# Relative attention: the projections of the next batches stand in the scoring phase, one piece per chunk

## The chip, the core and the metric

The kernel runs on one core of one Trainium2 chip. The metric is the device time of one execution in microseconds (us); lower is better. Beside the times there is one execution taken by the hardware profiler, with every instruction of the core's engines: TensorE (PE, and PEld for its weight loads), VectorE (DVE), ScalarE (ACT), GpSimd (POOL), and SyncE (SP), which here only issues DMAs.

## The reference, cut to what matters

Four blocks follow each other: causal attention, a ternary feed-forward, attention with relative positions, and a mixture of experts. The change touches the third alone. It computes, for 16 batches of 256 tokens with 16 heads of 16 dimensions:

```python
qh = (q @ Wq.T + bq).reshape(B, Sq, H, d).transpose(0, 2, 1, 3)      # q is the normalised x
kh = (k @ Wk.T + bk).reshape(B, Sk, H, d).transpose(0, 2, 1, 3)      # k and v come from ctx
vh = (v @ Wv.T + bv).reshape(B, Sk, H, d).transpose(0, 2, 1, 3)
qk = jnp.einsum('bhqd,bhkd->bhqk', qh, kh)
q_rk = jnp.einsum('bhqd,qkd->bhqk', qh, r_k)                          # r_k: a row of a table per key - query
attn = jax.nn.softmax((qk + q_rk) / scale, axis=-1)
w1 = jnp.einsum('bhqk,bhkd->bhqd', attn, vh)
w2 = jnp.einsum('bhqk,qkd->bhqd', attn, r_v)
out = (w1 + w2).transpose(0, 2, 1, 3).reshape(B, Sq, E) @ Wo.T + bo
```

## The kernel before

`relative_attention` takes the batches in four rounds of four batches. A round has four **turns**, one for each quarter (64) of the queries, so there are 16 turns, and `run` calls `step(h, ...)` with h from -1 to 16. In turn h three things run together on each engine, in an order written out by hand: the *front* of turn h+1 (its scores), the *back* of turn h (softmax and weighted sums), and the *tail* of turn h-1 (division by the sum, output projection, residual, store).

On PE a turn has three phases, one after the other:

- The **placing phase**, 16 chunks (line 1522): chunk c computes the relative scores of turn h+1 (line 1535), which ACT copies out of PSUM in 12 chunks (line 1406) and DVE in 4 (line 1295). Beside it PE spreads the row maxima of turn h (line 1546), DVE adds them to the scores (`take_shift`, line 1286) and ACT takes the exponential (line 1393).
- The **scoring phase**, 16 chunks (line 1554): the scores of queries with keys (line 1566), which DVE adds to the relative ones (line 1316), and the weighted sums of turn h (line 1588). A chunk's scores use one of two PSUM banks, so PE waits in chunk c for the addition of chunk c-2.
- The **offsets phase** (line 1619): the weighted sums over offsets (line 1613), between them the turned maxima over keys (DVE line 1326, PE line 1602, DVE line 1333), which give the row maxima.

The offset sums are copied (line 1432), moved by 16 small DMAs on SP's queue (line 1125) and added by POOL (line 1176); only then can PE start the tail. In the first two turns of a round (t is 0 or 1, `late` is 0) the tail stands in the placing phase: turned sums at chunks 8 and 9 (line 1506), turned rows at chunk 11 (line 1511), output product at chunk 14 (line 1518), and then DVE's last addition (line 1281). In the other two turns it stands in the scoring phase.

The projections of the next round's batches run in the turns where `project_next` holds: the first two turns of the first three rounds, h = 0, 1, 4, 5, 8 and 9, two batches (a pair u) in each. A pair is 18 pieces, which the code calls fills, f = 0 to 17, nine for each batch: two turn ctx (CT) and two turn x (XT), each two PE transposes (line 1461) and an ACT copy (line 1367); four are matmuls for queries and keys (QK, line 1470), each followed by ACT's high part (line 1374), DVE's remainder (line 1244), and with the next piece ACT's middle part (line 1359) and POOL's low part (line 1154); one is the values (V, line 1476), which DVE adds up (line 1250). Before the x of a batch is turned, DVE normalises it (`normalise`, lines 1220 to 1229), with a power on POOL (`invert`, line 1148) in its midst; f = 0 and f = 9 start that. SP writes the six parts of each batch to DRAM (`pack_parts`) when they are done.

`fill_at(c)` says which piece stands in which chunk: f = 0 to 13 in the placing phase, in chunks 2 to 15, and f = 14 to 17 in the scoring phase, in chunks 0, 2, 4 and 6. On PE a piece is the last thing of a placing chunk and the first of a scoring chunk. On DVE `project` is the last thing in a placing chunk and stands before the addition in a scoring chunk. At the start of a round (t = 0) POOL copies the new values to their place (line 1172) once the weighted sums of the turn before are done; before the change that copy stands behind `invert(u, 0)` in POOL's order.

## Time and profile before

| | us |
|---|---|
| median of 3 runs | 2313.06 |
| lowest, highest | 2312.68, 2321.97 |
| profiled execution, device time | 2309.97 |
| its span, first to last instruction | 2308.1 |
| relative attention in it, first placing to last offset sum | 709 to 1600 |
| placing + scoring phase of turns 0, 1, 4, 5, 8, 9 (with projections) | 47.1, 50.6, 53.4, 50.8, 51.6, 52.8 |
| placing phase of turns 12, 13 (tail, no projections) | 25.7, 24.7 |
| scoring phase of turns 12, 13 | 11.9, 11.9 |
| offsets phase | 12.2 in most turns |

The table's phases are from PE's first placing matmul (line 1535) to its first score (line 1566), from there to the first offset sum (line 1613), and from there to the next turn's first placing matmul. The profiled execution is 3.1 us below the median of the runs.

### The profile page before, as it was taken

How to read it: one execution, taken by the hardware profiler on the slowest of the kernel's cores; microseconds unless marked ns; L12 is line 12 of the kernel's file. 1: busy time of each engine (PE TensorE's matmuls, PEld its weight loads, DVE VectorE, ACT ScalarE, POOL GpSimd, SP SyncE). 2: the span in 40 equal slices, each digit the busy share in tenths (PEclk: the TensorE clock that was granted, in tenths of full speed). 3: DMA queues.
4: the chain of work that ended last, by engine and by line, in shares of the span. 5: the costliest groups of instructions: out<-in, count | busy, mean ns of one | idle time of the engine just before them, and what ended most of it. 6: DMA issues, size and time to landing. Idle time of an engine off the chain costs nothing. (4 is left out here: it accounts for less than half of the span.)

```text
span 2308.1 us, 52796 instructions
## 1 busy us (share of the span) xinstructions
PE 1738.1 (75%) x22308; PEld 1329.5 (58%) x22308; DVE 1258.5 (55%) x2416; ACT 793.1 (34%) x1420; POOL 656.3 (28%) x594
## 2 busy tenths in 40 slices
PE   5999999379564889888889887795566576677665
PEld 3777776268543667666667665674344354455443
DVE  5766666267332768666776677684477521111113
ACT  2555554133131443344334433342165411111110
POOL 2121211067420110021011101101000078888882
PEclk9999999689875788778878877787677589988896
DMA  6787875213245123322322232101122156565567
GB/s 139 151 153 139 145 139 96 78 64 101 62 133 110 47 75 57 66 66 74 66 60 70 67 76 42 43 21 29 61 71 81 45 143 129 116 135 121 124 123 237
DMA packets 224844, 216.79 MB, mean 94 GB/s; under 512 B 62724, under 2 KB 200430, under 8 KB 224096
## 3 DMA queue, kind: packets, MB, share of 16 engines
q1 hardware_dynamic: 194080, 179.01, 32.9%
q0 software_dynamic: 24576, 27.05, 6.9%
q10 hardware_dynamic: 5952, 7.35, 0.9%
q8 instruction: 177, 2.90, 0.5%
q14 instruction: 59, 0.48, 0.1%
HBM read 147.08 MB, written 72.45 MB: 95 GB/s over the span
## 5 line engine op out<-in xcount | busy, mean ns | idle before, releaser
L2128 DVE TENSOR_TENSOR e_hT<-e_sil,e_ps_gu 128x256 f32<-128x256 f32 x64 | 26.9, 421 | 323.4 <-ACT e_sil L2150 323.4
L1316 DVE TENSOR_TENSOR r_score<-r_ps_s,r_score 128x512 f32<-128x512 f32 x256 | 172.2, 689 | 47.1 <-PE r_ps_s L1566 42.9
L2157 ACT ACTIVATE e_y<-e_ps_y,k_rows 128x256 f32<-128x256 f32 x128 | 53.7, 471 | 323.3 <-DMA base_scratch<-e_y,k_token 162.4
L1535 PE MATMUL r_ps_s<-r_q,r_rk 96*128 96x64 bf16 x2048 | 148.6, 236 | 20.3 <-DMA r_q<-parts_scratch 13.0
L1176 POOL TENSOR_TENSOR r_avT<-r_avT,r_w 128x1024 f32<-128x1024 f32 x16 | 37.7, 2355 | 439.4 <-DMA r_w<-r_w_raw 439.4
L2092 POOL DMA_INDIRECT k_rows<-rows_w_scratch,k_token x128 | 135.0, 1055 | 90.7 <-issue 90.4
L1286 DVE TENSOR_TENSOR r_score<-r_score,r_ps_t 128x1024 f32<-128x1024 f32 x128 | 154.2, 1215 | 10.6 <-PE r_ps_t L1546 9.9
L332 DVE TENSOR_REDUCE a_row_max<-a_ps_max 128x2 f32<-128x512 f32 (+1 forms) x192 | 130.3, 685 | 53.1 <-PE a_ps_max L482 28.7
L1535 PEld LDWEIGHTS r_ps_s<-r_q,r_rk 96*128 96x128 bf16 x2048 | 128.0, 120 | 48.1 <-issue 20.3
L1406 ACT ACTIVATE r_score<-r_ps_s 128x512 f32<-128x512 f32 x192 | 111.5, 601 | 113.0 <-PE r_ps_s L1535 111.8
L1566 PE MATMUL r_ps_s<-r_q,r_k 96*128 96x64 bf16 x2048 | 115.0, 203 | 46.3 <-DMA r_k<-parts_scratch 32.1
L1393 ACT ACTIVATE r_score<-r_score 128x1024 f32<-128x1024 f32 x128 | 136.1, 1063 | 29.9 <-DVE r_score L1286 28.6
L424 ACT ACTIVATE a_p<-a_ps_exp 128x512 f32<-128x512 f32 x192 | 111.7, 595 | 86.8 <-PE a_ps_exp L503 61.5
L2193 PE MATMUL e_ps_last<-e_wd,e_h_last 128*64 128x256 f32 x128 | 43.2, 422 | 120.6 <-DVE e_h_last L2129 119.0
L1566 PEld LDWEIGHTS r_ps_s<-r_q,r_k 96*128 96x128 bf16 x2048 | 84.7, 103 | 78.4 <-DMA r_k<-parts_scratch 33.0
L1588 PE MATMUL r_ps_b<-r_score,r_v_all 128*32 128x64 f32 x4096 | 118.2, 238 | 0.0
L1613 PE MATMUL r_ps_b<-r_score,r_rv 128*32 128x64 f32 x4096 | 104.5, 244 | 12.0 <-issue 12.0
L2106 POOL DMA_INDIRECT base_scratch<-e_y,k_token x64 | 102.4, 1600 | 20.7 <-issue 19.0
L1333 DVE TENSOR_REDUCE r_row_max<-r_ps_t 128x4 f32<-128x512 f32 x128 | 88.3, 690 | 36.1 <-PE r_ps_t L1602 35.4
L2106 POOL DMA_INDIRECT slots_in_scratch<-e_y,k_token x64 | 102.4, 1600 | 19.5 <-issue 19.2
L1613 PEld LDWEIGHTS r_ps_b<-r_score,r_rv 128*32 128x32 f32 x4096 | 78.3, 115 | 39.5 <-issue 39.5
L694 POOL TENSOR_TENSOR f_h_lo<-f_h,f_h_hi 128x512 fp32r<-128x512 f32 x64 | 88.7, 1391 | 34.2 <-DVE f_h_hi L765 34.2
(299 smaller groups left out, 4163.4 us busy)
## 6 DMA issues: line engine op xcount, KB each, us to landing
a_q<-parts_scratch SPq DMA_DIRECT2D x96, 128.0 KB, 4.2
a_k<-parts_scratch SPq DMA_DIRECT2D x96, 128.0 KB, 7.0
r_q<-parts_scratch SPq DMA_DIRECT2D x96, 128.0 KB, 3.1
e_wg<-in_L_ffn_expert_wg SPq DMA_DIRECT2D x64, 128.0 KB, 2.4
e_wu<-in_L_ffn_expert_wu SPq DMA_DIRECT2D x64, 128.0 KB, 3.1
e_wd<-in_L_ffn_expert_wd SPq DMA_DIRECT2D x64, 128.0 KB, 3.4
r_k<-parts_scratch SPq DMA_DIRECT2D x4, 1536.0 KB, 14.3
rows_w_scratch<-m_row SPq DMA_DIRECT2D x8, 640.0 KB, 3.2
```

What stands on the lines that cost most here:

```text
L332: dve.tensor_reduce(row_max[:, t, h0:h0 + n], ps_max[s % 2][:].rearrange("p (h k) -> p h k", h=n), AX.X, ALU.max).then_inc(maxed, 1)
L424: act.activation(out.rearrange("p h q -> p (h q)"), ps_exp[c % 2][:], ACT.Exp).then_inc(expd, 1)
L1286: dve.tensor_tensor(part, part, bcast(ps_t[m % 2][:], NT), ALU.add).then_inc(shifted, 1)
L1316: dve.tensor_tensor(part, ps_s[c % 2][:].rearrange("p (c e q) -> p c q e", c=4, e=2), part, ALU.add).then_inc(added, 1)
L1393: act.activation(part, part, ACT.Exp, scale=float(DH) ** -0.5).then_inc(expd, 1)
L1406: act.activation(by_query[1 - par][:, c // 8, :, q0:q0 + 8, :], ps_s[c % 2][:].rearrange("p (q c e) -> p c q e", c=HC, e=2), ACT.Copy).the ...
L1535: ins = pe.matmul(ps_s[c % 2][:, n * BH:(n + 1) * BH], rk6[:, j:j + P], q_now[:, :, q, :], start=True, stop=True)
L1566: ins = pe.matmul(ps_s[c % 2][:, n * CQ:(n + 1) * CQ], k6[:, h0 + n, k * P:(k + 1) * P], q_now[:, (h0 + n) // 2, :, n % 2], start=True, st ...
L1588: ins = pe.matmul(ps_b[g // 8][32 * j:32 * j + 32, (g % 8) * CQ:(g % 8 + 1) * CQ], v_all[:, first:first + 32], by_query[par][:, k, hd // 2 ...
L1613: ins = pe.matmul(out, rv[:, m * DH:m * DH + 32], by_query[par][:, k, :, q, :], start=(k == 0), stop=(k == NT - 1), skip_group_check=True, ...
L2092: pool.indirect_dma_start(out=rows[u][:, c, :], out_offset=None, in_=rows_w, in_offset=bass.IndirectOffsetOnAxis(ap=token[:, e * C + c:e * ...
L2106: pool.indirect_dma_start(out=sums[e % 2], out_offset=bass.IndirectOffsetOnAxis(ap=token[:, e * C + c:e * C + c + 1], axis=0), in_=y[e % 2 ...
```

## The change

Two pieces, f = 0 and 1, now stand in the last two placing chunks, and f = 2 to 17 in the 16 scoring chunks, one in each. In POOL's order `invert(u, 0)` now stands behind the copy of the values and the tail. In SP's order the tail's rows are written before the second batch of the pair is loaded, and all twelve part writes come after that.

```diff
+        EARLY = 2
+
         def fill_at(c):
-            if c < CH:
-                return c - 2 if c >= 2 else None
-            return CH - 2 + (c - CH) // 2 if c % 2 == 0 and c < CH + 8 else None
+            if c < CH - EARLY:
+                return None
+            return c - (CH - EARLY)
...
+            def write_rows(h):
+                sp.wait_ge(out_ready, START + h + 1)
+                for s in range(NS):
+                    sp.dma_start(o_rows[h // 4, h % 4, s], halves[s]).then_inc(out_written, 16)
...
+                if tail and t < NP:
+                    write_rows(h - 1)
                 if project_next:
                     load(u, 1)
-                    for k in range(2):
-                        pack_parts(u, 0, k)
-                if tail:
-                    sp.wait_ge(out_ready, START + (h - 1) + 1)
                     for s in range(NS):
-                        sp.dma_start(o_rows[(h - 1) // 4, (h - 1) % 4, s], halves[s]).then_inc(out_written, 16)
-                if project_next:
-                    for k in range(2):
-                        pack_parts(u, 1, k)
+                        for k in range(2):
+                            pack_parts(u, s, k)
+                if tail and t >= NP:
+                    write_rows(h - 1)
...
             def step(h, front, back, tail, project_next):
                 i, t = divmod(h, 4)
                 u = NP * (i + 1) + t
-                if project_next:
-                    invert(u, 0)
                 if t == 0 and back:
...
                 if project_next:
+                    invert(u, 0)
                     take_low(u, 0)
                     invert(u, 1)
...
-                    if project_next and c >= 2:
+                    if project_next and fill_at(c) is not None:
                         project(u, fill_at(c))
...
                 if project_next:
-                    for f in range(CH - 2, FILLS):
+                    for f in range(EARLY, FILLS):
                         project(u, f, h + 1)
```

What stands in a row now, at three places. A row is a line of the kernel, an operation, what is written and read, and its size; the lines of the changed kernel stand 3 to 4 further down.

PE in turn 1, from the tail's output product (chunk 14 of the placing phase) on, before:

```order
L1518 MATMUL r_ps_b<-r_wo,r_att 128x256 x4
L1461 MATMUL r_ps_proj<-r_ident,r_x_in 128x128 x2
L1535 MATMUL r_ps_s<-r_q_0,r_rk 128x64 x8
L1546 MATMUL r_ps_t<-r_shift,r_pick_row 128x128 x4
L1470 MATMUL r_ps_proj<-r_xT,r_wq_dh 128x256 x4
L1566 MATMUL r_ps_s<-r_q_0,r_k 128x64 x8
L1588 MATMUL r_ps_b<-r_score,r_v_all 32x64 x8
L1566 MATMUL r_ps_s<-r_q_0,r_k 128x64 x8
L1588 MATMUL r_ps_b<-r_score,r_v_all 32x64 x8
L1470 MATMUL r_ps_proj<-r_cT,r_wk_dh 128x256 x2
```

and now:

```order
L1522 MATMUL r_ps_b<-r_wo,r_att 128x256 x4
L1465 MATMUL r_ps_proj<-r_ident,r_ctx_in 128x128 x2
L1539 MATMUL r_ps_s<-r_q_0,r_rk 128x64 x8
L1550 MATMUL r_ps_t<-r_shift,r_pick_row 128x128 x4
L1465 MATMUL r_ps_proj<-r_ident,r_ctx_in 128x128 x2
L1465 MATMUL r_ps_proj<-r_ident,r_x_in 128x128 x2
L1570 MATMUL r_ps_s<-r_q_0,r_k 128x64 x8
L1592 MATMUL r_ps_b<-r_score,r_v_all 32x64 x8
L1465 MATMUL r_ps_proj<-r_ident,r_x_in 128x128 x2
L1570 MATMUL r_ps_s<-r_q_0,r_k 128x64 x8
L1592 MATMUL r_ps_b<-r_score,r_v_all 32x64 x8
L1474 MATMUL r_ps_proj<-r_xT,r_wq_dh 128x256 x2
```

At this place the pair's first piece now stands where its twelfth stood, and the turned x stands ahead of the first scores.

DVE in turn 1, from the tail's last addition (written to r_x_out) on, before:

```order
L1281 TENSOR_TENSOR r_x_out<-r_x_out,r_ps_b 128x512
L1244 SCALAR_TENSOR_TENSOR r_rest<-r_ps_proj,r_bq,r_q_hi 128x256
L1286 TENSOR_TENSOR r_score<-r_score,r_ps_t 128x2x512
L1244 SCALAR_TENSOR_TENSOR r_rest<-r_ps_proj,r_bq,r_q_hi 128x256
L1316 TENSOR_TENSOR r_score<-r_ps_s,r_score 128x512 x2
```

and now:

```order
L1285 TENSOR_TENSOR r_x_out<-r_x_out,r_ps_b 128x512
L1224 BN_STATS r_stats<-r_x_in 128x6 x2
L1228 BN_AGGR r_moments<-r_stats 128x2 x2
L1230 TENSOR_SCALAR r_moments<-r_moments 128x2
L1233 TENSOR_SCALAR r_x_in<-r_x_in,r_moments,r_rstd 128x256 x2
L1290 TENSOR_TENSOR r_score<-r_score,r_ps_t 128x2x512
L1320 TENSOR_TENSOR r_score<-r_ps_s,r_score 128x512 x2
```

The normalisation of the pair's first batch moved here from chunk 2, between the tail's last addition and the eighth `take_shift`.

POOL from the last two tails of round 0 into turn 4, before:

```order
L1176 TENSOR_TENSOR r_avT<-r_avT,r_w 128x1024
L1179 TENSOR_TENSOR r_x_out<-r_x_out,r_bo 128x512
L1148 TENSOR_TENSOR r_rstd<-r_moments,r_neg_half 128x2
L1172 COPY r_v_all<-r_v_new 128x128x16
L1176 TENSOR_TENSOR r_avT<-r_avT,r_w 128x1024
```

and now:

```order
L1179 TENSOR_TENSOR r_avT<-r_avT,r_w 128x1024
L1182 TENSOR_TENSOR r_x_out<-r_x_out,r_bo 128x512
L1175 COPY r_v_all<-r_v_new 128x128x16
L1179 TENSOR_TENSOR r_avT<-r_avT,r_w 128x1024
L1182 TENSOR_TENSOR r_x_out<-r_x_out,r_bo 128x512
L1153 TENSOR_TENSOR r_rstd<-r_moments,r_neg_half 128x2
```

The copy of the values no longer stands behind the power of turn 4's normalisation.

## Rows read from the trace of the kernel before

**Rows 1.** Busy time by stretch (us, each engine, clock): placing plus scoring, turns 0, 1, 4, 5, 8, 9

```profile
760.10:807.20 47.10, 41.52 (x609) 32.58 (x612) 32.09 (x54) 24.25 (x45) 8.85 (x11) 0.78 0.17 46
819.40:870.00 50.60, 43.57 (x630) 34.80 (x632) 32.71 (x59) 25.23 (x46) 10.55 (x12) 0.87 0.33 85
978.80:1032.20 53.40, 46.83 (x627) 37.16 (x630) 34.36 (x59) 25.03 (x46) 12.45 (x13) 0.78 0.30 80
1044.40:1095.20 50.80, 43.79 (x630) 34.90 (x632) 32.70 (x59) 25.24 (x46) 10.57 (x12) 0.87 0.32 84
1203.90:1255.50 51.60, 44.22 (x627) 35.14 (x630) 34.22 (x59) 25.31 (x46) 12.47 (x13) 0.83 0.32 83
1267.70:1320.50 52.80, 46.25 (x634) 36.64 (x636) 32.74 (x59) 25.30 (x46) 10.55 (x12) 0.81 0.31 81
```

**Rows 2.** The same view: placing, turns 2, 12, 13, then scoring, turn 13

```profile
882.20:895.20 13.00, 12.12 (x162) 9.75 (x162) 11.24 (x13) 11.59 (x18) 0.67 (x1) 0.67 0.13 30
1431.10:1456.80 25.70, 18.39 (x181) 14.94 (x180) 13.29 (x18) 12.40 (x19) 3.60 (x2) 0.60 0.20 52
1480.90:1505.60 24.70, 16.48 (x181) 13.67 (x180) 13.21 (x18) 12.24 (x19) 3.60 (x2) 0.65 0.20 54
1505.60:1517.50 11.90, 11.41 (x386) 9.03 (x387) 11.42 (x18) 3.04 (x4) 0.00 (x0) 1.00 0.11 26
```

**Rows 3.** Timeline, turn 13: PE's wait ahead of the tail (start, length, engine, line)

```profile
1495.40 1.11 PE L1506 MATMUL r_ps_b<-r_ident,r_avT 128*128 128x128 f32 x4 [7.61 <-POOL r_avT L1176]
```

**Rows 4.** Timeline, end of turn 13's placing phase, on DVE and ACT

```profile
1504.98 0.69 DVE L1281 TENSOR_TENSOR r_x_out<-r_x_out,r_ps_b 128x512 f32<-128x512 f32 x1 [1.20 <-PE r_ps_b L1518]
...
1505.77 1.22 DVE L1286 TENSOR_TENSOR r_score<-r_score,r_ps_t 128x1024 f32<-128x1024 f32 x1
1505.93 1.05 ACT L1393 ACTIVATE r_score<-r_score 128x1024 f32<-128x1024 f32 x1
```

**Rows 5.** Timeline, turn 5: a piece that turns ctx, and first and last of a normalisation

```profile
1067.29 0.44 PE L1461 MATMUL r_ps_proj<-r_ident,r_ctx_in 128*128 128x128 f32 x2 [1.06 <-DMA r_ctx_in<-in_ctx]
...
1067.96 0.75 DVE L1220 BATCH_NORM_STATS2 r_stats<-r_x_in 128x6 f32<-128x256 f32 x2 [2.37 <-DMA r_x_in<-x_scratch]
...
1070.12 0.74 DVE L1229 TENSOR_SCALAR r_x_in<-r_x_in,r_moments,r_rstd 128x256 f32<-128x256 f32 x2 [0.82 <-POOL r_rstd L1148]
```

**Rows 6.** Timeline, turn 5's scoring phase: a key piece, its ACT and DVE steps, a value piece

```profile
1083.87 1.13 PE L1470 MATMUL r_ps_proj<-r_cT,r_wk_dh 128*128 128x256 f32 x4
...
1084.83 0.40 PE L1566 MATMUL r_ps_s<-r_q,r_k 96*128 96x64 bf16 x8
1085.04 0.47 ACT L1374 ACTIVATE r_k_hi<-r_ps_proj,r_bk 128x256 bf16<-128x256 f32 x1 [1.22 <-PE r_ps_proj L1470]
...
1085.54 0.48 DVE L1244 SCALAR_TENSOR_TENSOR r_rest<-r_ps_proj,r_bk,r_k_hi 128x256 f32<-128x256 f32 x1 [0.98 <-ACT r_k_hi L1374]
...
1085.94 1.28 DVE L1316 TENSOR_TENSOR r_score<-r_ps_s,r_score 128x512 f32<-128x512 f32 x2
...
1086.25 1.99 PE L1476 MATMUL r_ps_proj<-r_wv_he,r_cT 128*128 128x256 f32 x8
```

**Rows 7.** Busy time by stretch: scoring phase of turns 4 and 5

```profile
1012.30:1032.20 19.90, 17.79 (x399) 13.74 (x401) 13.43 (x22) 4.53 (x9) 2.80 (x4) 0.83 0.18 46
1077.80:1095.20 17.40, 15.29 (x401) 11.97 (x403) 13.34 (x22) 4.54 (x9) 2.82 (x4) 1.00 0.22 55
```

**Rows 8.** The same view: offsets phase of turns 3 and 11

```profile
966.60:978.80 12.20, 11.19 (x307) 8.34 (x295) 10.73 (x17) 1.83 (x3) 0.00 (x0) 1.00 0.01 4
1416.00:1431.10 15.10, 12.53 (x307) 9.24 (x297) 12.57 (x17) 1.84 (x3) 1.90 (x1) 0.89 0.03 8
```

**Rows 9.** Timeline, start of turn 11's offsets phase: POOL's copy and DVE's maxima

```profile
1416.43 1.90 POOL L1172 COPY r_v_all<-r_v_new 128x2048 f32<-128x2048 f32 x1 [14.90 <-issue]
1416.63 2.25 DVE L1326 TENSOR_TENSOR r_cT<-r_score 128x512 f32<-128x512 f32 x1
1418.81 0.68 DVE L1326 TENSOR_TENSOR r_xT<-r_score 128x512 f32<-128x512 f32 x1
```

More of the change, by code:

```diff
@@ L1411, in step @@
                         copy_rows()
-                    if project_next and c >= 2:
+                    if project_next and fill_at(c) is not None:
                         project(u, fill_at(c), h + 1)
@@ L1551, in step @@
                         take_tail(c)
-                    if project_next and c >= 2:
+                    if project_next and fill_at(c) is not None:
                         project(u, fill_at(c), h - 1 if tail else None)
```

## The prediction

> **What bounds the kernel now.** Only the six turns with projections change (0, 1, 4, 5, 8 and 9), so I read relative attention by turns and phases, and took a turn's bound from the engine that waits last in it. First the busy times by stretch: placing and scoring phase together take 47.1 us in turn 0, which has no tail, and 50.6, 53.4, 50.8, 51.6 and 52.8 us in turns 1, 4, 5, 8 and 9 [rows 1]. In none of them is an engine busy throughout: in turn 5 PE is busy 43.8 of 50.8 us, DVE 32.7, ACT 25.2. So these phases are chains of waits with PE as the fullest link.
>
> Then the same view for turns that do the same work without projections. Turn 2 has neither projections nor a tail in its placing phase and needs 13.0 us for it; turns 12 and 13 have the tail there and need 25.7 and 24.7 us [rows 2]. The timeline says why: PE waits 7.6 us for POOL's addition of the moved offset sums before it can turn them [rows 3], and then the tail's chain runs to the end of the phase. Before the change, this wait is filled with pieces of the projection. The scoring phase is the opposite: without pieces it lasts 11.9 us, PE is busy 11.4 of them and DVE 11.4 [rows 2]. **So the change takes work out of a phase that holds an idle stretch of nearly 8 us in five of the six turns, and puts it into one where PE has none.**
>
> **The placing phase after the change.** The twelve pieces f = 2 to 13 leave it. What is left is the phase of turns 12 and 13: the tail still waits for the DMAs of the offset sums, which come after the end of the turn before, whatever the projections do. I take 25.7 us where a round starts (turns 4 and 8, as turn 12), 24.7 us for the second turn of a round (1, 5, 9, as turn 13), and 13.0 us for turn 0, as turn 2 [rows 2]. The two pieces that stay in chunks 14 and 15 are four PE transposes, 0.44 us for two [rows 5]; PE then waits for DVE anyway (next), so they cost nothing here. Without that cover they would cost 0.9 us a turn.
>
> **The start of the scoring phase.** Its first piece turns x, and so PE waits for the normalisation, with the first scores behind it on PE. DVE starts the normalisation after the tail's last addition, which ends at 1505.67 in turn 13, the moment at which the scoring phase now starts [rows 4]. One normalisation lasts from 1067.96 to 1070.86, 2.9 us, the wait for POOL's power included [rows 5]. Behind it on DVE stand the eighth `take_shift` (1.22 us), behind that on ACT the eighth exponential (1.05 us) [rows 4], and behind that the two copies of the turned x. They have 128x256 elements like ACT's step of 0.47 us in [rows 6], so 0.94 us. The first query piece needs both copies: 2.9 + 1.22 + 1.05 + 0.94 = 6.1 us, with a few releases some 6.2 us, after the phase's start, and in that time PE does two chunks and two pieces of small work.
>
> **The other 14 chunks.** A chunk without a piece is 11.9 / 16 = 0.74 us [rows 2], so 10.4 us. A query or key piece delays the chunk's scores by 1084.83 - 1083.87 = 0.96 us; the value piece lasts 1.99 us [rows 6]. Eight and two of them give 7.7 + 4.0 us, the four turning pieces of the second batch 4 x 0.44 = 1.8 us [rows 5]. Does DVE keep up? In a piece's chunk its remainder starts 1085.54 - 1083.87 = 1.67 us after the piece, and the addition 0.40 us after that, with 0.64 us for one addition [rows 6]. The next chunk but one needs that addition, and it is 2 x (0.96 + 0.74) = 3.4 us later: yes, so PE is the bound. The second normalisation does show. It begins when DVE has added the values (0.64 us, an addition of the same size) and the scores behind them, 1.3 us after the value piece, and ends at 4.2 us. PE meanwhile has one chunk, then two turning pieces and their chunks, 3 x 0.74 + 2 x 0.44 = 3.1 us. It stands 1.1 us, and some 0.2 us more for the addition behind it, 1.3 us in all. Sum: 10.4 + 7.7 + 4.0 + 1.8 + 1.3 = 25.2 us. **A scoring phase with pieces is 6.2 + 25.2 = 31.4 us.**
>
> **The sum by turns.** Turns 1, 5, 9: 3 x (24.7 + 31.4) = 168.3 us, against 50.6 + 50.8 + 52.8 = 154.2: +14.1. Turns 4 and 8: 2 x (25.7 + 31.4) = 114.2 against 105.0: +9.2. Turn 0: 13.0 + 31.4 = 44.4 against 47.1: -2.7. Together +20.6 us.
>
> **POOL's order.** At the start of a round the copy of the values stood behind the power of turn 4's (8's) normalisation, so it ran in the placing phase. Now nothing holds it back but the weighted sums of the turn before, as at turn 12: there it ran at the very start of turn 11's offsets phase, and DVE's first maximum took 2.25 us instead of 0.68 [rows 9]. That phase lasted 15.1 us at a granted clock of 0.89, against 12.2 us at 1.00 in turn 3 [rows 8]. I expect turns 3 and 7 to become like turn 11: 2 x 2.9 = +5.8 us. The bounds are 0 (if the copy falls beside an instruction that it does not disturb) and 5.8; I take the upper, because the place is the same as turn 11's. For turn 0 the copy moves into the stretch ahead of the turns, where DVE has nothing that waits.
> By the Trainium skill (SBUF — State Buffer, Who interferes with whom) a DVE instruction with two inputs in SBUF and a GpSimd instruction that reads SBUF lock each other out for a whole instruction. That alone would give the 1.6 us by which the maximum was longer, 3.2 us in both turns; the trace has 2.9 a turn, since PE's clock fell after it waited, and the sum goes by the trace.
>
> **The clock.** In turn 5 the scoring phase had the clock at 1.00 and took 17.4 us, in turn 4 at 0.83 and took 19.9 us [rows 7], with the same instructions: PE fell to its low level (1.2 of 2.4 GHz) within the phase. After the change every one of the six phases begins with some 6 us in which PE does little, behind a placing phase at 0.60 to 0.67 [rows 2]. No row shows that sequence; the bounds by the nearest rows are 0 and 2.5 us a turn, and I take the middle, 1.25, as turns 4 and 5 differ in nothing else: 6 x 1.25 = +7.5 us.
> The Trainium skill (TensorE: Matmul & The Clock Gate, HAM oscillation) says that recurring idle gaps make every burst behind them start slow. By that rule it would be the upper bound each time, +15 instead of +7.5 us.
>
> **SP.** Its DMAs are the same. The rows of the tail are written when its last addition is done, at the scoring phase's start; the load of the second batch behind that, issued once the fourth piece is done, is needed some 10 us later. The part writes end early in the offsets phase, and the offset sums' DMAs that they share the queue with start at its end, 12.2 us later. I cost that at nothing; without that cover it would be the tail's wait.
>
> **Total.** 20.6 + 5.8 + 7.5 = +33.9 us. From the profiled execution's 2309.97 us this gives 2344; the median of the runs is 3.1 us higher, so 2347 us. The bounds of the unknown terms make it 2313 + 20.6 = 2334 to 2313 + 41.4 = 2354.
>
> **The rivals.** The sum can be turned around: with the copy's 5.8 us the change costs nothing if a scoring phase with pieces takes 27.0 us (6 x 27.0 + 138.5 = 306.3 - 5.8, where 138.5 us are the six placing phases). Below 25.1 us the kernel is faster by over 0.5%, above 28.9 us slower by that much; 0.5% (11.6 us) is about what a measurement of this kernel can tell from no change.
> - *Faster or even: the scoring phase becomes as dense as PE allows.* Place: its start. If the two waits for the normalisations did not show, it would be 16 x 0.74 + 7.7 + 4.0 + 6 x 0.44 = 26.2 us: -10.6 us, 2302, or 2308 with the copy. For it: PE is the fullest engine, and a transposing piece starts its scores earlier than its 0.44 us says. Half a us less in a phase is 3 us in the kernel, so it reaches some 2296. Against it: the normalisation stands behind the tail's last addition in DVE's order, and that addition ends where the phase begins. It decides where the first query piece starts less than 1.8 us into the phase. Chance 0.10.
> - *About the same: only the first normalisation is hidden.* Then 31.4 - 2.9 = 28.5 us a phase and no clock loss: +9 us, 2322. For it: the part of PE that waits in chunk 14 for the product gives DVE room, if the product is late; against it the same order. Chance 0.12.
> - *Much slower: the clock stays low through the scoring phase.* PE's 23.9 us of work in the 14 chunks would double: 6 x 23.9 = +143 us more, some 2490. Turn 2's placing phase ran at 0.67 with PE busy 12.1 of 13.0 us [rows 2]; against it, the scoring phase of turn 4 was back at an average of 0.83. Chance 0.04.
> - That the moved pieces do not move is out: the rows of the order show them in their new places.
>
> **How the numbers follow.** The forecast, with its bounds and some 10 us on either side for what the sum rounds, has 0.74. The range is 2318 to 2368: it takes in the second rival, and leaves out the first, the third and the forecast's outer ends, together 0.2. Chances: faster by over 0.5% 0.06 (half of the first rival), within 0.5% 0.16 (the other half and most of the second), slower 0.78.
>
> **What would show it.** In the changed profile: placing phases of about 25 us with PE idle 7 to 8 us before the tail, and 13 us in turn 0; scoring phases of 31 to 34 us in six turns; in each a wait of PE for line 1233 (x normalised) of 2 to 3 us at its start and 1 us in chunk 9; ACT's copies of x behind the eighth exponential; DVE's first maximum at 2 us and an offsets phase of 15 us in turns 3 and 7. The prediction falls if the placing phases are shorter than 24 us in the tail turns, or if the scoring phases take under 29 us.

## The result, and the profile after

The changed kernel takes 2357.18 us, the median of three runs (2352.85 to 2357.28), against 2313.06 before: a ratio of 1.0169, with a 95% interval of 1.0144 to 1.0194. It is slower, as forecast, and 10 us slower than the 2347 us predicted. The profiled execution has a span of 2355.4 us, 47.3 more than before. Taken once more beside the kernel before on another occasion, the ratio was 1.0156 (1.0121 to 1.0192).

The first view is the busy time by stretch, placing and scoring phase together, for turns 0, 1, 4, 5, 8 and 9 of the kernel after, as in [rows 1]. Columns: length, then busy us and instructions of PE, PEld, DVE, ACT and POOL, then PE's granted clock, DMA share, GB/s.

```profile
762.10:807.50 45.40, 41.83 (x613) 33.02 (x615) 30.31 (x53) 24.69 (x45) 7.01 (x10) 0.74 0.16 43
820.00:878.30 58.30, 45.91 (x634) 36.68 (x636) 32.30 (x58) 25.66 (x46) 10.62 (x12) 0.77 0.26 70
988.50:1045.60 57.10, 46.01 (x629) 36.84 (x632) 32.32 (x58) 25.68 (x46) 10.61 (x12) 0.76 0.26 71
1058.20:1117.30 59.10, 46.39 (x629) 37.14 (x632) 32.17 (x58) 25.67 (x46) 10.62 (x12) 0.77 0.26 69
1229.60:1288.00 58.40, 47.32 (x629) 37.80 (x632) 32.24 (x58) 25.66 (x46) 10.62 (x12) 0.74 0.25 69
1300.60:1359.70 59.10, 46.91 (x629) 37.56 (x632) 32.25 (x58) 25.66 (x46) 10.63 (x12) 0.74 0.26 68
```

Together 337.4 us, against 306.3 in [rows 1]: 31.1 of the 47.3 us are here. Turn 0, which has no tail, is 1.7 us shorter; each of the others is 4 to 8 us longer.

The same view for turn 5 alone, now by its placing phase, its scoring phase, and within the latter the first 6.0 us and the 5.0 us behind the second normalisation:

```profile
1058.20:1087.40 29.20, 18.27 (x188) 14.97 (x188) 15.57 (x26) 14.28 (x22) 4.31 (x3) 0.69 0.27 72
1087.40:1117.30 29.90, 28.12 (x443) 22.17 (x445) 16.60 (x33) 11.40 (x24) 6.31 (x9) 0.85 0.25 65
1087.40:1093.40 6.00, 6.00 (x80) 4.65 (x79) 2.50 (x5) 2.21 (x5) 0.00 (x0) 0.53 0.30 90
...
1106.40:1111.40 5.00, 5.00 (x72) 3.84 (x70) 1.77 (x3) 1.54 (x4) 0.73 (x1) 0.66 0.00 0
```

In the scoring phase PE is busy 28.1 of 29.9 us: it looks dense. But in its first 6 us PE works at a granted clock of 0.53, almost wholly at the lower of its two levels (1.2 of 2.4 GHz), and in 5 us later at 0.66. At half the clock the same work takes PE longer: in the first experiment below, the same phase at a clock of 1.00 has PE busy for 24.3 us.

The timeline of turn 5, from the wait for the tail to the second query piece, and at the second batch (start, length, engine, line; in brackets the idle time before and what ended it):

```profile
1072.31 1.12 PE L1510 MATMUL r_ps_b<-r_ident,r_avT 128*128 128x128 f32 x4 [7.23 <-POOL r_avT L1179]
...
1083.34 0.69 DVE L1285 TENSOR_TENSOR r_x_out<-r_x_out,r_ps_b 128x512 f32<-128x512 f32 x1 [3.15 <-PE r_ps_b L1522]
...
1083.94 0.74 DVE L1224 BATCH_NORM_STATS2 r_stats<-r_x_in 128x6 f32<-128x256 f32 x2
...
1086.11 0.74 DVE L1233 TENSOR_SCALAR r_x_in<-r_x_in,r_moments,r_rstd 128x256 f32<-128x256 f32 x2 [0.82 <-POOL r_rstd L1153]
1086.76 1.22 DVE L1290 TENSOR_TENSOR r_score<-r_score,r_ps_t 128x1024 f32<-128x1024 f32 x1
1086.90 0.69 PE L1465 MATMUL r_ps_proj<-r_ident,r_x_in 128*128 128x128 f32 x2 [2.23 <-DVE r_x_in L1233]
...
1088.01 1.06 ACT L1397 ACTIVATE r_score<-r_score 128x1024 f32<-128x1024 f32 x1 [2.18 <-DVE r_score L1290]
...
1088.97 0.67 ACT L1371 ACTIVATE r_xT<-r_ps_proj 128x256 f32<-128x256 f32 x2
...
1089.57 0.66 PE L1592 MATMUL r_ps_b<-r_score,r_v_all 128*32 128x64 f32 x16
...
1090.16 2.08 PE L1474 MATMUL r_ps_proj<-r_xT,r_wq_dh 128*128 128x256 f32 x4
...
1093.15 1.13 PE L1474 MATMUL r_ps_proj<-r_xT,r_wq_dh 128*128 128x256 f32 x4
...
1104.36 0.44 PE L1465 MATMUL r_ps_proj<-r_ident,r_x_in 128*128 128x128 f32 x2 [1.61 <-DVE r_x_in L1233]
...
1106.65 2.04 PE L1474 MATMUL r_ps_proj<-r_xT,r_wq_dh 128*128 128x256 f32 x4
...
1111.54 1.13 PE L1474 MATMUL r_ps_proj<-r_cT,r_wk_dh 128*128 128x256 f32 x4
```

The chain of [rows 4 to 6] stands there link by link: tail's last addition, normalisation, shift, exponential, two copies, first query piece, 6.13 us from the end of the addition (1084.03) to 1090.16. The last 0.5 us of it are PE's own: the copies end at 1089.64, and PE, which waits for nothing in front of the query piece, is still at its weighted sums. PE's wait for the tail, 7.23 us, stands empty now, as the 7.61 us of turn 13 did in [rows 3]. And the first query piece itself lasts 2.08 us, against 1.13 for the key piece in [rows 6]: that is the clock.

The offsets phases of turns 3 and 7, and of turn 0 for those that follow a scoring phase with pieces; then DVE's first maxima beside POOL's copy in turn 7:

```profile
974.70:988.50 13.80, 11.23 (x307) 8.36 (x295) 12.32 (x17) 1.84 (x3) 1.90 (x1) 1.00 0.02 4
1213.50:1229.60 16.10, 13.54 (x303) 10.06 (x291) 12.48 (x17) 1.84 (x3) 1.90 (x1) 0.79 0.01 3
807.50:820.00 12.50, 11.13 (x303) 8.30 (x291) 11.05 (x18) 1.83 (x3) 0.00 (x0) 1.00 0.08 22
```

```profile
1213.83 1.90 POOL L1175 COPY r_v_all<-r_v_new 128x2048 f32<-128x2048 f32 x1 [14.62 <-issue]
1214.04 2.25 DVE L1330 TENSOR_TENSOR r_cT<-r_score 128x512 f32<-128x512 f32 x1
1216.21 0.68 DVE L1330 TENSOR_TENSOR r_xT<-r_score 128x512 f32<-128x512 f32 x1
```

POOL's busy time shows where the copy is: 1.90 us in turns 3 and 7, where [rows 8] has 0.00 for turn 3. The maximum took 2.25 us, just as in [rows 9].

### The profile page after: what moved, and what is told of

Its sections match the earlier page's. It is cut to its first block and busy times, and to the rows that moved or that the text cites. A ratio compares the mean times of both kernels' runs of the same rounds, so it can differ in the third digit from the quotient of the medians.

```text
span 2355.4 us, 52796 instructions
## 1 busy us (share of the span) xinstructions
PE 1762.2 (75%) x22308; PEld 1349.8 (57%) x22308; DVE 1256.7 (53%) x2416; ACT 795.7 (34%) x1420; POOL 656.6 (28%) x594
## 5 line engine op out<-in xcount | busy, mean ns | idle before, releaser
L1539 PE MATMUL r_ps_s<-r_q,r_rk 96*128 96x64 bf16 x2048 | 143.5, 236 | 23.1 <-DMA r_q<-parts_scratch 12.7
L1539 PEld LDWEIGHTS r_ps_s<-r_q,r_rk 96*128 96x128 bf16 x2048 | 122.0, 121 | 49.6 <-ACT r_score L1410 24.8
L1397 ACT ACTIVATE r_score<-r_score 128x1024 f32<-128x1024 f32 x128 | 136.5, 1067 | 19.2 <-DVE r_score L1290 17.9
L1570 PEld LDWEIGHTS r_ps_s<-r_q,r_k 96*128 96x128 bf16 x2048 | 95.4, 106 | 67.3 <-DMA r_k<-parts_scratch 32.4
L2110 POOL DMA_INDIRECT slots_in_scratch<-e_y,k_token x64 | 102.4, 1600 | 19.5 <-issue 18.9
```

The lines of the kernel that those rows point to most:

```text
L1397: act.activation(part, part, ACT.Exp, scale=float(DH) ** -0.5).then_inc(expd, 1)
L1539: ins = pe.matmul(ps_s[c % 2][:, n * BH:(n + 1) * BH], rk6[:, j:j + P], q_now[:, :, q, :], start=True, stop=True)
L1570: ins = pe.matmul(ps_s[c % 2][:, n * CQ:(n + 1) * CQ], k6[:, h0 + n, k * P:(k + 1) * P], q_now[:, (h0 + n) // 2, :, n % 2], start=True, st ...
L2110: pool.indirect_dma_start(out=sums[e % 2], out_offset=bass.IndirectOffsetOnAxis(ap=token[:, e * C + c:e * C + c + 1], axis=0), in_=y[e % 2 ...
```

## The experiments

The theory: the change costs what it does because the scoring phase now starts with a chain behind the tail, which stops PE, and because PE's clock falls behind each stop; POOL's copy adds some 6 us. The rival: the phase is simply too full, and PE's added work is the cost. Phase lengths below are from the first matmuls of the phases in each trace, as in the tables above; "the six" are turns 0, 1, 4, 5, 8 and 9.

### The first normalisation early

On POOL, and then on DVE (`in_step` is true for the pieces in the placing chunks of a turn):

```diff
+                if project_next:
+                    invert(u, 0)
                 if tail:
...
                 if project_next:
-                    invert(u, 0)
                     take_low(u, 0)
```

```diff
-                if f in (0, NORM_1):
+                if f == NORM_1 or (f == 0 and not in_step):
                     normalise(u, f // NORM_1)
...
+                    if project_next and c == 6:
+                        normalise(u, 0)
```

> The changed kernel, but DVE normalises the pair's first x in chunk 6 of the placing phase, and POOL's power for it stands behind the copy of the values and ahead of the tail's addition; nothing else moves. Theory (the first query piece waits for tail, normalisation, eighth shift, eighth exponential and two copies in a row): the 2.9 us of the normalisation leave the chain, the first query piece starts some 3.2 us after the scoring phase instead of 6.1, the six scoring phases last about 27 us instead of 29.9, and the whole is 6 x 2.9 = 17 us shorter: 2340 us, 1.012 of the kernel before; up to 8 us less still if PE's clock falls less. Rival (PE has so much work in the phase that the normalisation hides in it): 2357, phases of 29.9 us as now.

Measured: 1.0109 (1.0070 to 1.0149). Turn 5, by stretch (placing, scoring) and on the timeline (tail's last addition, first two query pieces, and the first query and first key piece of the second batch):

```profile
1054.30:1079.80 25.50, 17.25 (x188) 14.39 (x188) 15.40 (x26) 13.30 (x21) 4.31 (x3) 0.67 0.27 73
1079.80:1106.70 26.90, 24.30 (x444) 19.39 (x445) 16.73 (x33) 12.38 (x26) 6.33 (x9) 1.00 0.31 82
```

```profile
1078.40 0.69 DVE L1286 TENSOR_TENSOR r_x_out<-r_x_out,r_ps_b 128x512 f32<-128x512 f32 x1 [1.21 <-PE r_ps_b L1525]
...
1082.44 1.13 PE L1477 MATMUL r_ps_proj<-r_xT,r_wq_dh 128*128 128x256 f32 x4 [0.43 <-ACT r_xT L1374]
...
1084.11 1.13 PE L1477 MATMUL r_ps_proj<-r_xT,r_wq_dh 128*128 128x256 f32 x4
...
1097.62 1.13 PE L1477 MATMUL r_ps_proj<-r_xT,r_wq_dh 128*128 128x256 f32 x4
...
1100.97 1.13 PE L1477 MATMUL r_ps_proj<-r_cT,r_wk_dh 128*128 128x256 f32 x4
```

From the end of the addition (1079.09) to the first query piece it is 3.35 us now, 2.8 less: the normalisation's price, to 0.1 us. In five turns the scoring phase lasts 26.9 us at a clock of 1.00; the six take 306.6 us in this trace, as before the change. The rival falls: the same pieces in the same chunks, and the 31 us are gone in this trace. Some 14 of them are the chain (2.8 us in each of the five tail turns), 14 the clock (2.7 to 2.9 us from the first query piece to the end of the phase), and 3 lie ahead of the tail's last addition. Yet the times did not fall so far, so the kernel was taken again.

> The same kernel as the first experiment once more, with more rounds, since its traced execution (placing and scoring of the six turns 306.6 us, as many as the 306.3 of the kernel before) and the median of its times (22 us above the kernel before) say two things. If the trace speaks for the kernel, 0.4% above the kernel before, some 1.002 to 1.005: what is left is POOL's copy and the later value addition. If the clock of many executions falls in phases in which it did not fall in the trace, 1.010 to 1.012 again.

Measured: 1.0059 (1.0039 to 1.0079). The two intervals overlap between 1.0070 and 1.0079; the second reaches into the first guess (1.002 to 1.005) and leaves out the other (1.010 to 1.012), and its middle is in neither. The second trace says why one trace was not enough. Its scoring phases of turns 4 and 5, and 6 us of turn 4 behind the second normalisation:

```profile
1014.20:1043.90 29.70, 27.11 (x448) 21.41 (x449) 16.85 (x33) 12.34 (x26) 6.32 (x9) 0.89 0.28 73
1083.20:1110.10 26.90, 24.29 (x444) 19.40 (x445) 16.72 (x33) 12.36 (x26) 6.33 (x9) 1.00 0.32 82
...
1032.00:1038.00 6.00, 6.00 (x81) 4.63 (x79) 1.77 (x3) 1.81 (x4) 0.73 (x1) 0.60 0.00 0
```

The second normalisation stops PE in every such turn; behind it the clock fell in turn 4 and did not in turn 5. The fall in turn 4 costs 2.8 us, and how many there are differs between executions: scoring phases of over 28 us stand in turn 0 alone in the first trace and in turns 0, 1, 4 and 8 in the second, where the six take 321.7 us, 15.4 more than before the change. So the early normalisation brings back all of the 31 us in one trace and half of them in the other.

### Filling the stops

```diff
+                if warm is not None and f == QK - 2:
+                    pe.wait_ge(shifted, warm)
...
+                        if n == 0 and warm is not None:
+                            for _ in range(5 if s == 0 else 4):
+                                pe.matmul(ps_t[0][:, 0:S], wq_dh[:, 0, 0:P], wk_dh[:, 0, :], start=True, stop=True)
                         if n == 0:
                             pe.wait_ge(xn_ready, START + u * 4 + s * 2 + NT)
...
+                    if n == 0 and s == 0 and warm is not None:
+                        for _ in range(3):
+                            pe.matmul(ps_t[0][:, 0:S], wq_dh[:, 0, 0:P], wk_dh[:, 0, :], start=True, stop=True)
                     if n == 0:
                         pe.wait_ge(inputs_copied, START + u * 8 + s * 4 + 4)
```

> The changed kernel with matmuls added that nobody reads (PE, one half of a query piece each): five ahead of the first turned x, three ahead of the first query piece, four ahead of the second batch's turned x, all at places where PE waits now. Theory (PE's clock falls since it waits at these places, and the scores and pieces behind them pay for it): the granted clock of the scoring phases rises from 0.85 to over 0.93 and the whole is 7 to 15 us shorter: 2342 to 2350. Rival (the low clock lies beside waits and costs little): the clock rises but the time stays, 2355 to 2360; second rival (the clock falls for a reason before the phase): clock and time stay, or the time grows by up to 10 us for the added work, 2357 to 2367.

Measured: 1.0152 (1.0110 to 1.0193), 2350.3 us. Turn 5, placing and scoring phase:

```profile
1059.50:1088.20 28.70, 21.26 (x197) 17.28 (x197) 15.42 (x26) 14.28 (x22) 4.31 (x3) 0.64 0.28 74
1088.20:1115.50 27.30, 27.23 (x462) 22.10 (x463) 16.77 (x33) 11.39 (x24) 6.34 (x9) 1.00 0.26 70
```

All six scoring phases last 27.26 us at a clock of 1.00, with more work in them than the 29.9 us of the changed kernel had: seven of the twelve extra matmuls lie in the phase, and it ends 2.6 us sooner. The loss to the clock is real. The time doesn't show it: its interval holds the changed kernel's 1.0156 to 1.0169 too, so the traces carry the verdict here. The placing phases are 6.6 us longer in all than in the trace after. In turn 0 (1.8 us of it) the five matmuls ahead of the first turned x may be the cause; in the tail turns the extra time lies ahead of the tail's last addition, where nothing was added: 25.6 to 26.7 us to it, as in the second trace of the changed kernel (the last experiment, 25.6 to 26.4), against 23.8 to 26.0 in the first.

### POOL's copy, late, and alone

```diff
-                if t == 0 and back:
-
-                    pool.wait_ge(v_ready, START + NB * i + NB)
-                    pool.wait_ge(av_done, START + 2 * h)
-                    pool.sem_inc(tick, 1)
-                    pool.tensor_copy(v1[:, :, :, 0:DH], v_new[:]).then_inc(v_placed, 1)
                 if tail:
...
+                if t == 0 and back:
+
+                    pool.wait_ge(v_ready, START + NB * i + NB)
+                    pool.wait_ge(av_done, START + 2 * h)
+                    pool.sem_inc(tick, 1)
+                    pool.tensor_copy(v1[:, :, :, 0:DH], v_new[:]).then_inc(v_placed, 1)
                 if project_next:
                     invert(u, 0)
```

> The changed kernel, but POOL copies the values behind the tail's two additions instead of at the start of the offsets phase of the turn before. Theory (the copy holds up DVE's first maximum, and what PE waits there lowers its clock): the offsets phases of turns 3, 7 and 11 go from 13.8, 16.1 and 16.2 us to some 12.4, so about 9 us less: 2348, 1.0150 of the kernel before; turn 3 and 7 alone are 5.5 of it. Rival (these phases are long for another reason, such as the DMAs of the keys): 2357, and DVE's first maximum still takes over 2 us.

Measured: 1.0150 (1.0113 to 1.0188). Turn 7's offsets phase:

```profile
1212.80:1225.00 12.20, 11.19 (x307) 8.35 (x295) 10.73 (x17) 1.84 (x3) 0.00 (x0) 1.00 0.04 8
```

Turns 3, 7 and 11 all take 12.21 us, DVE's first maximum 0.69, and the block of relative attention is 8.8 us shorter than in the trace after: as expected. The ratio too is the one expected, but its interval holds the changed kernel's own ratios, so it is the trace that shows the gain. The reverse, in the kernel before:

```diff
-                if project_next:
-                    invert(u, 0)
                 if t == 0 and back:
...
                     pool.tensor_copy(v1[:, :, :, 0:DH], v_new[:]).then_inc(v_placed, 1)
+                if project_next:
+                    invert(u, 0)
                 if tail:
```

> The kernel before with one part of the change alone: POOL's copy of the values stands ahead of the power of the first normalisation, all pieces stand where they stood. Theory: the copy runs at the start of turn 3's and turn 7's offsets phase, these take 13.8 and 16.2 us instead of 12.2, and the whole is 5.5 us longer: 2318.6, 1.0024 of the kernel before. Rival (the copy falls beside work that it does not disturb, or the lost time is caught up in the placing phase, where PE waits for the tail): 2313, 1.000.

Measured: 1.0001 (0.9983 to 1.0019). Offsets phases of turns 3, 7 and 11:

```profile
969.80:983.50 13.70, 11.13 (x302) 8.27 (x291) 12.23 (x17) 1.85 (x3) 1.91 (x1) 1.00 0.02 4
1194.80:1210.90 16.10, 13.54 (x304) 10.04 (x292) 12.49 (x17) 1.85 (x3) 1.91 (x1) 0.79 0.04 8
1423.60:1437.40 13.80, 11.23 (x307) 8.38 (x296) 12.33 (x17) 1.85 (x3) 1.91 (x1) 1.00 0.02 6
```

The phases of turns 3 and 7 grew as expected, by 1.6 and 3.9 us; the time did not, and the expected 1.0024 lies outside the interval. Turn 11, which has the copy in both kernels, cost 1.3 us less here than in [rows 8], since the clock stayed up. So the collision is shown and costs 1.6 us in its phase each time; the rest, up to 2.4, goes with a clock of 0.79 and comes and goes. What the copy alone is worth in the median is below what these runs resolve.

### Both normalisations and the copy out of the way

This is the first experiment and the late copy, with the second normalisation cut in two (line numbers aside, DVE and POOL only):

```diff
+                if in_step and f == NORM_1 - 3:
+                    take_moments(u, 1)
+                if in_step and f == NORM_1 - 1:
+                    apply_moments(u, 1)
...
-                    take_low(u, 0)
+                    take_low(u, 0, range(2))
                     invert(u, 1)
+                    take_low(u, 0, range(2, 4))
                     take_low(u, 1)
```

> The changed kernel with the normalisations out of the way and the copy late: the first in placing chunk 6, as in the first experiment; the second cut in two, its moments ahead of the third part of the first batch and its application ahead of the first batch's value addition; POOL's copy behind the tail's additions. Theory: six times 1.7 us less than the first experiment at the second batch's start and three times 1.6 us in the offsets phases, scoring phases of some 25.2 us: 8 us below the kernel before in the trace, 2305, 0.996. Rival (the second normalisation only moves the wait, to the value piece or to the additions behind it): scoring phases stay at 26.9 us, about 2 us above the kernel before, 1.001.

Measured: 0.9985 (0.9968 to 1.0002). Turn 5's scoring phase:

```profile
1078.10:1103.00 24.90, 24.08 (x444) 19.46 (x446) 17.10 (x33) 12.32 (x26) 6.33 (x9) 1.00 0.34 89
```

With the stops gone the phase is 24.9 us in four turns (25.2 in turn 8, 26.4 in turn 0), and the six take 302.3 us, 4 less than before the change. So the full phase can hold the pieces at about the price that the idle one had; it is the edges that decide. The expected ratio, 0.996, was missed: it lies just below the interval, the rival's 1.001 just above it.

### Sharing the pieces out

The first batch's nine pieces stay in placing chunks 2 to 10, the second's nine stand in scoring chunks 0 to 8; POOL and SP as before the change:

```diff
-        EARLY = 2
+        EARLY = 9
...
-            if c < CH - EARLY:
-                return None
-            return c - (CH - EARLY)
+            if c < CH:
+                return c - 2 if 2 <= c < 2 + EARLY else None
+            return EARLY + c - CH if c < CH + FILLS - EARLY else None
```

> The pieces shared out differently: the first batch of a pair (f = 0 to 8) stays in the placing phase, in chunks 2 to 10 as before the change, the second (f = 9 to 17) stands in scoring chunks 0 to 8; POOL's and SP's orders are those of before. Theory (an idle stretch of nearly 8 us in the placing phase takes six of the pieces for nothing; the scoring phase pays 11.9 + 4 x 0.44 + 4 x 0.96 + 2.0 us and some 1.5 for its normalisation): placing 29 to 30, scoring 21 us, 1 to 2 us less than before in five turns and 5 in turn 0: 2301, 0.995. Rival (the pieces behind the tail's wait hold up the phase as all fourteen did, since their parts stand behind the tail on POOL): placing 33 us, scoring 21 to 23: 2325, 1.005.

Measured: 0.9972 (0.9954 to 0.9990). Turn 5, placing and scoring phase, and the first 10 us of the latter in two halves:

```profile
1045.60:1073.00 27.40, 25.64 (x216) 20.57 (x215) 17.79 (x31) 17.82 (x32) 7.05 (x7) 0.75 0.44 116
1073.00:1095.00 22.00, 19.60 (x420) 15.36 (x421) 15.12 (x29) 7.80 (x16) 3.52 (x5) 0.92 0.20 50
...
1073.00:1078.00 5.00, 2.66 (x70) 2.00 (x71) 4.00 (x11) 3.04 (x6) 0.71 (x1) 1.00 0.24 52
1078.00:1083.00 5.00, 5.00 (x73) 3.83 (x70) 1.84 (x5) 0.94 (x2) 0.00 (x0) 0.66 0.02 3
```

The placing phase has 27.3 to 29.3 us in the tail turns, a little less than expected, so the rival is out; the scoring phase has 21.9 to 22.0 us, 1 us more than expected. Turn 0, of which 5 us less were expected, takes 47.6 us, 0.5 more than before. The start of the scoring phase is the same pattern in small: a stop behind the tail's last addition, and a low clock behind it. Next, two versions without it. One puts the first nine pieces ahead of the tail; its other edits are named in the expectation:

```diff
+        def fills_at(c):
+            if c < CH:
+                return (c,) if c < 7 else (7, 8) if c == 7 else ()
+            return (EARLY + c - CH,) if c < CH + FILLS - EARLY else ()
```

> A version made from the findings: the first batch's nine pieces in placing chunks 0 to 7, ahead of the wait for the tail; the second batch's nine in scoring chunks 0 to 8; both normalisations inside the placing phase, each cut in two; loads of x and ctx one phase earlier; POOL's low parts of the first batch ahead of the tail, its copy of the values never at the start of an offsets phase; ACT's eighth exponential behind the four copies. Theory (the cost was the start of the scoring phase, and the clock behind it): placing 26 to 28 us, scoring 19.5 to 20.5 at a clock of 1.00: 2280, 0.986. Rival (at the low clock of the placing phase nine pieces take longer than the wait for the tail, so they hold it up): placing 30 to 33 us: 2300 to 2313, 0.995 to 1.000.

Measured: 0.9973 (0.9955 to 0.9991). Turn 4, placing and scoring phase:

```profile
987.20:1021.60 34.40, 28.84 (x216) 22.83 (x216) 21.07 (x38) 18.09 (x32) 9.61 (x9) 0.65 0.31 77
1021.60:1039.40 17.80, 17.74 (x414) 14.32 (x415) 13.30 (x22) 7.68 (x15) 2.81 (x4) 1.00 0.35 91
```

The scoring phase is down to 17.9 to 18.0 us in turns 1, 4, 5, 8 and 9, as argued (22.0 in turn 0, at a clock of 0.78). But the placing phases of these turns are 29.2 to 34.7 us, and the time came out as the rival had it, not at 2280 us. The rival's cause is only part of it: PE does the nine pieces at a low clock, but behind them it still stands 2.40 us in front of the tail. POOL and PE in turn 4:

```profile
1006.68 0.67 POOL L1159 TENSOR_TENSOR r_k_low<-r_rest,r_k_mid 128x256 bf16<-128x256 f32 x1 [0.79 <-ACT r_k_mid L1387]
...
1007.31 2.35 POOL L1183 TENSOR_TENSOR r_avT<-r_avT,r_w 128x1024 f32<-128x1024 f32 x1
...
1009.71 0.66 PE L1539 MATMUL r_ps_b<-r_ident,r_avT 128*128 128x128 f32 x4 [2.40 <-POOL r_avT L1183]
```

In this version POOL's low parts of the first batch stand ahead of the tail's addition, which starts without a gap behind the last of them: the pieces hold up the tail by way of POOL. So the placing phase of the half-and-half kernel, which has the low parts behind the tail, was joined with this scoring phase:

```diff
+                    if project_next and c == 11:
+                        take_moments(u, 1)
+                    if project_next and c == 13:
+                        apply_moments(u, 1)
...
+                if project_next:
+                    for f in range(EARLY, EARLY + QK):
+                        project(u, f, h + 1)
                 if back:
                     take_exp(MC - 1)
                 if project_next:
-                    for f in range(EARLY, FILLS):
+                    for f in range(EARLY + QK, FILLS):
                         project(u, f, h + 1)
```

> The half-and-half kernel with the second batch's normalisation moved into the placing phase (moments in chunk 11, application in chunk 13), ACT's eighth exponential behind the four copies of the second batch, and turn 12's copy of the values behind the tail. Theory (the stall at the start of the scoring phase, 2.2 us of PE and a clock of 0.92, is all that the phase has too much): scoring phases of 17.9 us as in the split version instead of 21.9, placing phases as in the half-and-half kernel, turn 11's offsets phase 12.2 instead of 15.1: some 24 + 3 us less, 2288, 0.986 of the kernel before. Rival (the normalisation delays the tail on DVE, and the phase before pays for what the phase behind gains): 2305 to 2312, 0.994 to 0.997.

Measured: 0.9877 (0.9850 to 0.9904), a median of 2294.15 us. Turn 4, placing and scoring phase, and turn 11's offsets phase:

```profile
974.80:1003.30 28.50, 24.92 (x215) 20.15 (x215) 20.66 (x38) 17.89 (x31) 9.64 (x9) 0.76 0.41 111
1003.30:1021.20 17.90, 17.84 (x420) 14.40 (x421) 13.51 (x23) 7.68 (x16) 2.81 (x4) 1.00 0.25 62
...
1391.10:1403.30 12.20, 11.19 (x303) 8.31 (x293) 10.70 (x17) 1.84 (x3) 0.00 (x0) 1.00 0.04 9
```

The six take 278.6 us (306.3 before, 337.4 after the change). The scoring phase is 17.9 us, as expected, in turns 4 and 8 alone; it is 18.5 to 18.9 us in turns 1, 5 and 9 and 19.3 in turn 0. This version beats both kernels. The changed kernel beside it:

> The changed kernel itself once more, beside the last version on the same chip, since the kernel before varies by up to 1% there between executions. If its cost is what the traces say, the ratio is again 1.0169 within 0.004, and its six scoring phases last 29 to 30 us.

Measured: 1.0156 (1.0121 to 1.0192). Its scoring phases last 28.9 to 32.2 us, those of turns 1 and 9 (32.2 and 32.0) longer than expected, at a clock of 0.79 in both. The six take 342.7 us, 5.3 more than in the first trace.

## Why the prediction was right, and where its sizes were off

| term, us | predicted | measured in the trace after |
|---|---|---|
| placing phase to the tail's last addition, turns 1, 4, 5, 8, 9 | 24.7, 25.7, 24.7, 25.7, 24.7 | 24.9, 23.8, 25.8, 25.2, 26.0 |
| from there to the first query piece | 6.2 | 6.1 |
| rest of the scoring phase, clock left out | 25.2 | 24.3 (first experiment, clock 1.00) |
| clock, a turn | 1.25 | 2.8 (1.3 behind the first stop, 1.5 behind the second) |
| turn 0, both phases | 45.7 | 45.4 |
| the six together | +28.1 | +31.1 |
| copy, turns 3 and 7 | +5.8 | +5.5 |
| offsets phases of the six | 0 | +2.2 |
| turn 11's offsets phase | 0 | +1.1 |
| rest of relative attention, outside it | 0 | +2.0, +5.4 |

**The placing phase** was right in its mechanism and its sum: the five tail turns took 125.7 us to the tail's last addition, 125.5 predicted, and PE stood 6.7 to 7.8 us in front of the tail. That the sum agrees so closely is luck in part: single turns lie 1.9 us below to 1.3 us above, and in the second trace of the changed kernel the five take 130.3 us. The phase as the tables cut it, up to the first score, is longer by the wait for the first turned x, which the prediction booked under the scoring phase; so the scoring phases of that cut, 29.3 to 30.0 us, miss the 31 to 34 us that it named as a sign.

**The start of the scoring phase** was right to 0.1 us, and the first experiment shows its cause: without the normalisation the chain is 2.8 us shorter. The 0.1 us is luck in part: the two copies took 0.67 us instead of 0.94, and PE's own work at half the clock filled the gap. The rival that left this wait hidden, and the dense one, failed where the prediction said they would.

**The other 14 chunks** were 0.9 us too long without the clock. The second normalisation's stop was underrated, 1.6 us by the last row of the timeline above, against the 1.1 worked out for PE's wait; the pieces and chunks were overrated by as much and more. I have not split that further.

**The clock** is the term that was mis-sized: 1.25 us a turn, the middle between no loss and the 2.5 us between turns 4 and 5 in [rows 7], where 2.8 came. Every one of the six phases paid (29.3 to 30.0 us), and each at two places, behind each of the two stops. Turn 5 beside the same turn of the first experiment, from piece to piece: 1.3 us behind the first stop (1090.16 to 1093.15, against 1082.44 to 1084.11), 1.5 us behind the second (1106.65 to 1111.54, against 1097.62 to 1100.97). So 1.25 us fits the start, by luck, as the middle of two bounds; the prediction saw the 6 us start and did not count that the second stop, which it had found, would do the same. The Trainium skill (TensorE: Matmul & The Clock Gate, HAM oscillation) was the better guide with its rule that bursts behind recurring gaps start slow: it stood for the upper bound. That section tells of longer waits, for DMAs; here the clock fell behind stops of 2.2 and 1.6 us. The runs agree only in part, since behind the same 1.6 us stop the clock fell in turn 4 and stayed up in turn 5 of the same execution.

**POOL's copy** came where it was foretold, and in this trace about as long in sum: 1.6 us in turn 3 and 4.0 in turn 7. The single price of 2.9 us a turn hid that it is 1.6 for the collision and up to 2.4 for the clock; in the second trace of the changed kernel both turns lost 1.6 us, 3.1 in all, so the sum's agreement is luck. Alone, in the kernel before, the copy did not move the time. The Trainium skill (SBUF — State Buffer, Who interferes with whom) has the two lock each other out for a whole instruction, which fits the maximum of 2.25 us beside the copy's 1.90 (0.69 without it).

**Missed:** the offsets phase behind a scoring phase with a piece in its last chunk. DVE has to add the values ahead of the last scores and of the first maximum, and the phase lasts 12.57 us instead of 12.21. The kernels with nine pieces in the scoring phase have 12.21 again. The 5.4 us outside relative attention cannot be charged to the change: the code is the same, and in the traces of all kernels here the block starts anywhere from 709.1 to 717.5 us.

The sum on the profiled execution, 2344, missed its 2357 by 13: 3.0 in the six (clock up, chunks down), 2.2 in their offsets phases, 1.1 in turn 11, 2.0 elsewhere in the block, 5.4 outside, less 0.3 for the copy. By the ratio, 2347 is 1.0147 of the kernel before, within the measured interval.

What stays open: why the clock falls behind one stop and not behind another of the same length, why the placing phases of one kernel differ between executions (125.7 and 130.3 us to the tail's last addition), and why turn 0, which has no tail, kept a scoring phase of 29.3 us in both runs with the normalisation early.

## What to carry to other kernels

When filler work is moved into a full phase, do not only add up the work: look at the first piece, at what it waits for, and at what stands behind it in the same engine's order, because there the whole phase waits. Prepare its inputs in the phase before, in the slack of the engine that prepares them. And count a stop of PE twice, once for its length and once for what the clock takes from the work behind it, and look at more than one trace before pricing the second.

## What the hardware showed that I had not expected

In the changed kernel PE worked 6.0 us without a gap at a granted clock of 0.53, so a stop of 2.23 us was followed by a much longer slow stretch; the two slow stretches of that phase cost 2.8 us, beside the two stops of 2.23 and 1.61 us. Matmuls whose result nobody reads made the phase shorter, 27.3 instead of 29.9 us, with the clock at 1.00 throughout. And the clock is one reason why executions of one kernel differ here: the same scoring phase took 26.9 us or 29.7 us within one execution.
